# Order of work in the head of a two-layer graph network: graph 4's x, queries and scores ahead of parts of graphs 1 to 3

## The diff under test

Calls are moved on TensorE, ScalarE, VectorE and GpSimd; no call is added or dropped, and no function differs. `HEAD` is 4. TensorE issues graph 4's queries before graph 3's probabilities are turned. ScalarE rounds graph 4's x before graph 3's edge mask and graph 4's queries before graph 1's h, and exponentials of graph 4 and x of graph 5 go ahead of graph 2's masks. VectorE makes the low parts of graph 4's x and queries and turns graph 5's x ahead of graph 0's second-layer sums, and takes graph 4's scores before graph 3's attention residual. GpSimd makes the second layer's gamma constants before `h_low(0, 1)`, the bias sum of graph 4 before `h_low(0, 2)`, and graph 3's statistics before `scaled(0, 0)`.

```diff
--- before.py
+++ after.py
@@ -543,6 +543,7 @@
             scores(0, 3)
             pe.wait_ge(y0_set, 3 * T)
             values(0, 3)
+            query(0, HEAD)
             turn_prob(0, 3)
             pe.wait_ge(w1_ready, 1)
             pe.wait_ge(nb_hi_set, C)
@@ -552,7 +553,6 @@
             for d in range(C):
                 nb_chunk(0, 1, d)
             attention(0, 3)
-            query(0, HEAD)
             scores(0, HEAD)
             z_tiles(0, 1)
             pe.wait_ge(y0_set, HEAD * T)
@@ -732,6 +732,8 @@
             float_mask(0, 0, 1)
             query_hi(0, 3)
             squares(0, 0, 1)
+            act.wait_ge(v_made, 3)
+            x_hi(0, HEAD)
             edge_mask(0, 3)
             float_mask(0, 1, 0)
             for t in range(T):
@@ -742,24 +744,22 @@
             exponentials(0, 3)
             value_hi(0, 3)
             prob_hi(0, 3)
+            query_hi(0, HEAD)
             h_high(0, 1)
             squares(0, 0, 2)
-            act.wait_ge(v_made, 3)
-            x_hi(0, 4)
             edge_mask(0, 4)
             for t in range(T):
                 norm(0, 0, 2, t)
             for d in range(C):
                 neighbour_hi(0, 1, d)
             squares(1, 0, 0)
+            x_hi(0, HEAD + 1)
+            exponentials(0, HEAD)
             for j in range(J):
                 float_mask(0, 2, j)
             h_high(0, 2)
+            squares(0, 0, 3)
             norms(1, 0, 0)
-            query_hi(0, HEAD)
-            x_hi(0, HEAD + 1)
-            squares(0, 0, 3)
-            exponentials(0, HEAD)
             float_mask(0, 3, 0)
             value_hi(0, HEAD)
             query_hi(0, HEAD + 1)
@@ -1073,12 +1073,15 @@
             row_sums(0, 2)
             attention_residual(0, 2, 1)
             attention_residual(0, 2, 0)
+            x_lo(0, HEAD)
             score(0, 3, 0)
             score(0, 3, 1)
             for d in range(C):
                 neighbour_lo(0, 0, d)
             value_lo(0, 3)
             prob_lo(0, 3)
+            query_lo(0, HEAD)
+            next_turned(0, HEAD + 1)
             degrees(0, 1)
             dve.wait_ge(b1_in, 16)
             z_first(0, 0, 0)
@@ -1089,19 +1092,16 @@
             z_second(0, 0, 1)
             for t in range(T):
                 relu_residual(0, 0, t)
-            x_lo(0, 4)
             for d in range(C):
                 neighbour_lo(0, 1, d)
+            score(0, HEAD, 0)
+            score(0, HEAD, 1)
             row_sums(0, 3)
             attention_residual(0, 3, 1)
             attention_residual(0, 3, 0)
+            x_lo(0, HEAD + 1)
             degrees(0, 2)
             masks(0, HEAD, 0)
-            query_lo(0, HEAD)
-            next_turned(0, HEAD + 1)
-            score(0, HEAD, 0)
-            score(0, HEAD, 1)
-            x_lo(0, HEAD + 1)
             for t in range(T):
                 z_first(0, 1, t)
                 z_second(0, 1, t)
@@ -1254,16 +1254,16 @@
             statistics(0, 0, 1)
             x_bias(0, 3)
             hidden(0, 1)
+            root_gamma(1, gamma1_r)
             h_low(0, 1)
             statistics(0, 0, 2)
             hidden(0, 2)
             statistics(1, 0, 0)
+            x_bias(0, 4)
             h_low(0, 2)
-            x_bias(0, 4)
-            root_gamma(1, gamma1_r)
+            statistics(0, 0, 3)
             scaled(0, 0)
             end(0, 0)
-            statistics(0, 0, 3)
             x_bias(0, HEAD + 1)
             steps(pool, step, HEAD + 1)
             hidden(0, G - 3)
```

## What the kernel has to compute

```python
# layer 0
Q, K, V = x @ Wq, x @ Wk, x @ Wv
sc = einsum('bld,bmd->blm', Q, K) / sqrt(D)
sc = where(adj == 0, -inf, sc)        # a row without any edge: all 0
x = layer_norm(x + (softmax(sc) @ V) @ Wo + bo)
# layer 1
for j in (0, 1):
    mask = (adj == j + 1)
    direct[j] = (mask / (sum(mask, -1) + 1e-13)) @ x
out = relu(concat(direct) @ W + b) + x
return layer_norm(out)
```

## Baseline

| | |
|---|---|
| median of 3 runs | 372.02 us (371.34 to 372.03) |
| profiled execution: its own time | 370.86 us |
| profiled execution: span in the trace | 368.9 us |
| TensorE busy (matmuls) | 351.1 us, 95% |
| VectorE busy | 334.5 us, 91% |
| ScalarE busy | 330.6 us, 90% |
| GpSimd busy | 311.5 us, 84% |
| chain that ended last, by engine | PE 65%, ACT 10%, POOL 9%, DMA 5% |

### Profiler output for the unedited kernel

One profiled execution on the slowest core, in us unless ns is written; L12 is line 12 of the kernel. 1 busy time (PEld: TensorE's weight loads), 2 busy tenths in 40 slices (PEclk: granted clock), 3 DMA queues, 4 the chain that ended last, 5 costly groups with the idle time before them and its releaser, 6 DMA issues.

```text
span 368.9 us, 10095 instructions
## 1 busy us (share of the span) xinstructions
PE 351.1 (95%) x2638; PEld 334.6 (91%) x2638; DVE 334.5 (91%) x1101; ACT 330.6 (90%) x836; POOL 311.5 (84%) x392
## 2 busy tenths in 40 slices
PE   8999979999999999999999999999999999999771
PEld 7898869999999999999999999999999999999661
DVE  1798867999999999999999999999999999999775
ACT  2579976999999999999999999999999999999762
POOL 0258694899999999999999999999999989989964
PEclk9999989999999999999999999999999999999997
DMA  7648327577656766676666767676666687652202
GB/s 206 208 122 179 100 73 178 140 197 185 182 158 182 180 171 186 162 190 178 185 163 174 184 171 185 162 190 176 185 161 174 163 186 194 167 133 69 58 28 85
DMA packets 134983, 58.74 MB, mean 159 GB/s; under 512 B 101169, under 2 KB 134961, under 8 KB 134961
## 3 DMA queue, kind: packets, MB, share of 16 engines
q1 hardware_dynamic: 133856, 57.44, 60.4%
q10 hardware_dynamic: 1104, 1.05, 0.9%
HBM read 34.60 MB, written 15.47 MB: 136 GB/s over the span
## 4 chain that ended last, share of the span: by engine, by line
PE 65%; ACT 10%; POOL 9%; DMA 5%; SPq 4%; issue 4%; DVE 2%; DVEq 0%; POOLq 0%; ACTq 0%
PE bank L347 15%; PE bank L351 14%; PE bank L348 14%; PE bank L403 11%; PE bank L422 3%; PE bank L423 3%; PE bank L427 3%; ACT y L588 3%; DMA prob_blocks<-prob_scratch 2%; SPq L226 2%; ACT prob L631 2%; POOL rstd L1188 2%; ACT square L600 1%; DMA x_blocks<-in_x_dram 1%; POOL y L1232 1%
## 5 line engine op out<-in xcount | busy, mean ns | idle before, releaser
L588 ACT ACTIVATE y<-y,affine 128x256 f32<-128x256 f32 x124 | 67.3, 594 | 5.3 <-POOL affine L1194 5.3
L347 PE MATMUL bank<-w_lo,nb_hi 128*128 128x256 f32 x256 | 66.7, 283 | 1.8 <-ACT nb_hi L653 1.8
L348 PE MATMUL bank<-w_hi,nb_hi 128*128 128x256 f32 x256 | 66.6, 282 | 0.0
L600 ACT ACTIVATE square<-y,ln_sum 128x256 f32<-128x256 f32 x124 | 62.3, 503 | 1.4
L1225 POOL TENSOR_TENSOR x_bo<-x_s,bo_r 128x512 f32<-128x512 f32 x32 | 41.5, 1297 | 12.8 <-DMA bo_r<-in_L_gnn_bo_dram 10.0
L351 PE MATMUL bank<-w_hi,nb_lo 128*128 128x256 f32 x256 | 51.4, 282 | 0.1
L825 DVE TENSOR_SCALAR_CACHE_REDUCE mask_n<-adj_s 128x256 bf16<-128x256 int32 x128 | 50.9, 405 | 0.3
L347 PEld LDWEIGHTS bank<-w_lo,nb_hi 128*128 128x128 f32 x256 | 48.4, 189 | 2.7 <-ACT nb_hi L653 2.7
L1188 POOL TENSOR_TENSOR rstd<-var_eps,minus_half 128x2 f32<-128x2 f32 x64 | 44.6, 697 | 5.0
L348 PEld LDWEIGHTS bank<-w_hi,nb_hi 128*128 128x128 f32 x256 | 48.5, 189 | 0.0
L1232 POOL TENSOR_TENSOR y<-y,gamma_r 128x512 f32<-128x512 f32 x31 | 40.2, 1296 | 6.6 <-ACT y L588 5.0
(11 more groups left out here) (136 smaller groups left out, 1224.0 us busy)
## 6 DMA issues: line engine op xcount, KB each, us to landing
x_blocks<-in_x_dram SPq DMA_DIRECT2D x128, 64.0 KB, 2.3
adj_s<-in_adj_dram SPq DMA_DIRECT2D x32, 256.0 KB, 3.0
x_s<-in_x_dram SPq DMA_DIRECT2D x32, 256.0 KB, 2.8
out_dram<-y SPq DMA_DIRECT2D x31, 256.0 KB, 2.2
prob_scratch<-prob SPq DMA_DIRECT2D x27, 256.0 KB, 2.1
prob_blocks<-prob_scratch SPq DMA_DIRECT2D x108, 64.0 KB, 2.1
mask_t<-mask_n SPq DMA_TRANSPOSE x64, 2.8
w_s<-in_L_gnn_W_dram SPq DMA_DIRECT2D x1, 512.0 KB, 5.0
```

What stands on the lines that cost most here:

```text
L347: pe.matmul(dst, a_hi, b_lo, start=(n == 0), stop=False)
L348: pe.matmul(dst, a_hi, b_hi, start=False, stop=False)
L588: act.activation(y, y, ACT.Identity, bias=affine[:, g % 2, layer, 0, t:t + 1], scale=affine[:, g % 2, layer, 1, t:t + 1]).then_inc(norm_se ...
L600: act.activation(square[:, T * layer + t, :], (o_end, z_ps)[layer][t][:, 0:D] if g == G - 1 else y[:, t, :], ACT.Square, scale=-float(D), ...
```

## On the chip

Faster: a run takes 0.7% less time than it did.

The changed kernel took 368.62 us (median; 367.48 to 370.4), the kernel before 371.65 us beside it: a ratio of 0.993, with a 95% interval of 0.991 to 0.9949. It is 3.0 us faster.

What follows compares the result with a forecast made beforehand. TensorE was taken to bound the kernel. Savings of 2.6, 1.5 and 0.5 us made 4.6 us; with about 1 us of short waits given back, the stated net was about 3.8 us: 368.2 us, between 366.4 and 370.4 us.

Steps and rivals of the forecast that it cites:

- The wait of 2.6 us goes: In the head, before graph 4's scores: TensorE's wait for graph 4's rounded queries disappears, minus 2.6 us.
- 1.5 us of slow matmuls behind the wait go: In the head, some 3.4 us of slow work followed the idle stretch; about 1.5 us of it would be saved.
- 0.5 us at the turned probabilities: Query matmuls fill TensorE's 0.61 us wait for graph 3's probabilities; x's rounding takes a part back: minus 0.5 us.
- About 1 us of short waits at the second-layer products, given back: At the second-layer products, delayed work on other engines was expected to cost short waits, about 1 us together.
- The thinner lead of the other engines: Entering the steady steps, the engines have 1 to 2 us less lead over TensorE, with little idle time to regain it.
- The sum: Whole kernel: savings of 4.6 us and about 1 us of short waits, stated as net about 3.8 us, giving 368.2 us.

## Afterwards

### Why the prediction was right, and where it missed

The main cause of the gain is shown. Graph 4's rounded queries had come late, and TensorE stood 2.58 us before its scores. Making the queries before graph 3's probabilities are turned, and rounding them before graph 1's h, removed that wait: with only these moves made, the steady steps started at 56.52 us instead of 61.32, and the kernel took 368.25 us where the kernel before took 370.56 beside it. The whole change took 368.62 us against 371.65.

- **The wait of 2.6 us goes.** Right. In the changed kernel the scores follow attention with no wait.
- **1.5 us of slow matmuls behind the wait go.** Right in the profiled execution, too large as a mean. In the kernel before, matmuls behind the wait came 0.22 us apart and not 0.12, and its granted clock from 52 to 56 us was 0.74, part of it at 1.2 GHz. But in one group 13 of 27 executions of that kernel, and in another 2 of 11, had a mean granted clock of 0.994 or more, as if they had no such stretch. The saving also shows without it: among executions at 0.994 or more, moving only x, queries and their rounding took the median from 369.4 to 367.0 us. That the idle time brought the slow stretch stays argued. With the wait filled by matmuls without a use they came 0.12 us apart in one profile, but the median stayed (370.22 us against 370.56, ratio 1.0). The Trainium skill, "TensorE: Matmul & The Clock Gate", Part 1, says that the clock has only two levels and that the number of slow matmuls at a kernel's start varies from run to run. The granted clock in the windows read here lies between 0.50 and 1.00 of full speed, in keeping with two levels; how a kernel's start varies no run here shows. By the Trainium skill, "TensorE: Matmul & The Clock Gate", "Wait — 56ns, not 53.3ns?", 256 columns at 1.2 GHz come 213 ns apart, an estimate from its rule; the trace agrees with 0.21 to 0.22 us.
- **0.5 us at the turned probabilities.** Right to 0.1: they start 1.00 us later, with 1.4 us more work done before them.
- **About 1 us of short waits at the second-layer products, given back.** This is the step that missed. In the changed kernel those products have no wait at all. The main loss came from the one part of the change that the prediction did not weigh, GpSimd's layer-1 gamma constants ahead of the low part of graph 1's h: 1.74 us of waiting in TensorE, or 1.94 us in a second profile, followed there by slow matmuls. With the constants put back, the wait was gone and the steady steps started at 56.62 us instead of 58.14. With the constants left in place and only the loads of gamma and beta issued 5.6 us sooner, it was gone as well (56.41 us). So the constants' 1.8 us of work is harmless there, and the wait for beta to land is the cost. Moved forward alone in the kernel before, the constants made it slower, 375.37 us against 370.56. The forecast waits exist, but small: 0.75 us at those products, and only once the larger wait is taken away. The thinner lead of the other engines, which was the reason given for them, may have shown elsewhere: TensorE waited 0.66 us in two steady steps for low parts of turned probabilities.
- **The sum.** Its terms do not add up: 4.6 us less about 1 us is 3.6, not the 3.8 us stated. 3.0 us was measured, and 368.62 us lies 0.4 us from the forecast 368.2. Part of the agreement is luck: a term that was too large and a wait that was overlooked have opposite signs, and the kernel before itself measured 371.65 us beside the changed one and not the 372.02 us that the forecast started from.

What is left open: the final times do not separate the changed kernel from the ones without the new wait (ratios 0.993 and 0.9907 against 0.9909 and 0.9899, intervals overlapping). The 1.5 to 1.7 us are shown at the start of the steady steps, in one profile of each kernel against the changed kernel's first (in its second, with the slow matmuls, the steady steps started only at 60.03 us), and only suggested at the end. Nor is it settled whether a slow stretch in the last 20 us, 0.50 of full clock from 350 to 355 us in the profiled execution and absent in that of the kernel before, is met more often once the queries are moved. It looks so: a mean granted clock of 0.987 or less stands in 17 of 42 executions of the four kernels with moved queries and in 7 of 38 of the kernel before, but the mean does not say where the slow stretch lay.

### What to carry to other kernels

When several engines' programs are reordered, check each moved item for what it waits for itself, not only for its length: 1.8 us of constants would have fitted into idle time, and their wait for a transfer issued only at 38.71 us did not. The Trainium skill, "DMA: Bandwidth & Descriptors", Rules for kernel authors, says to issue a transfer early and wait for it late; the runs agree, with beta landing 4.2 us after its issue and the wait gone once it was issued sooner. And measure such a change at the place where it should act, here the start of the steady steps, because the end of a long kernel adds its own scatter of 1 to 2 us.

### What the runs showed of the hardware

Idle time of TensorE of 1.94 us (a second profile of the changed kernel), 2.58 us (the kernel before) and 2.95 us (only the constants moved forward) was followed by matmuls at half rate for some 3 to 3.5 us, and 1.74 us in the first profile of the changed kernel was not. In the second profile of the changed kernel the granted clock by stretches of 4 us was:

```profile
44.00:48.00 4.00, 2.06 (x10) 0.98 0.00 0
48.00:52.00 4.00, 4.00 (x23) 0.59 0.45 102
52.00:56.00 4.00, 4.00 (x36) 1.00 0.49 161
```

The columns are the stretch, its length, TensorE busy us (matmuls), granted clock, DMA share and GB/s. The fall comes after the idle stretch, when TensorE is fully busy again: 23 matmul records in 4 us against 36 in the next four, so 100% busy says nothing of the rate.

Shorter waits were met by a slow stretch as well, and not in every execution. Near the end all eight profiles have two waits of 0.7 to 1.0 us before and within graph 30's neighbour sums; four of them show slow matmuls behind these, four do not. TensorE's timeline of the changed kernel, where a pair of matmuls grows to 1.05 us, and of the kernel before, where it stays at 0.63 us:

```profile
347.23 0.74 PE L403 MATMUL bank<-maskT,h_lo 128*128 128x512 f32 x2 [0.98 <-POOL h_lo L1218]
...
348.37 1.05 PE L403 MATMUL bank<-maskT,h_lo 128*128 128x512 f32 x2
```

```profile
349.29 0.74 PE L403 MATMUL bank<-maskT,h_lo 128*128 128x512 f32 x2 [0.97 <-POOL h_lo L1218]
...
350.34 0.63 PE L403 MATMUL bank<-maskT,h_lo 128*128 128x512 f32 x2
```

Of small broadcast loads, this window of the DMA view of the changed kernel shows the time from issue to landing as its last figure, 3 to 4 us for 128 KB:

```profile
gamma_r<-in_L_gnn_gamma_dram SPq DMA_DIRECT2D x1, 128.0 KB, 3.3
beta_r<-in_L_gnn_beta_dram SPq DMA_DIRECT2D x1, 128.0 KB, 4.2
```
